# Relation layers of a graph network: slot fills issued in two blocks, inverse counts loaded for two groups at a time

### What is the reference?

```python
def _fast_rgcn_layer(x, src, tgt, edge_type, W_r, root_r, bias_r):
    N, d = x.shape
    R = W_r.shape[0]                                    # 16
    seg = tgt * R + edge_type
    msg = x[src]
    agg = segment_sum(msg, seg, num_segments=N * R).reshape(N, R, d)
    cnt = segment_sum(ones, seg, num_segments=N * R).reshape(N, R, 1)
    agg = agg / clip(cnt, 1.0, None)
    out = einsum('nrd,rdo->no', agg, W_r)
    return out + x @ root_r + bias_r
```

### Which lines change?

The order of TensorE's instructions in a pair: quads 0 to 3 of pair j+1 now stand together ahead of the eight `gathered` matmuls of pair j, and quads 4 and 5 with the spares together ahead of its `filled` matmuls. The loads of the inverses: eight places of two groups, a semaphore for each, each reloaded when the means of its pair are done. The matmuls and the bytes are the same.

```diff
-    s_wi = [p.sem("inverses") for _ in range(2)]
+    s_wi = [p.sem(f"inverses{k}") for k in range(TP)]
...
-        def inverses(h, rows, n):
-            e.dma_start(t.winv[h][:, 0:n, :], d["winv"][rows].rearrange("g r w -> g (r w)")
-                        .partition_broadcast(P)).then_inc(s_wi[h], 16)
+        def inverses(j, rows):
+            at = 2 * j % BATCH
+            e.dma_start(t.winv[j // HALF][:, at:at + 2, :], d["winv"][rows].rearrange("g r w -> g (r w)")
+                        .partition_broadcast(P)).then_inc(s_wi[j], 16)
...
                     pull(j % G_AHEAD, bass.ds(i * TP + (j + G_AHEAD), 1))
-                    if j == HALF:
-                        e.wait_ge(s_ev, i * TURN + (EV0 + l * NG + BATCH))
-                        inverses(0, bass.ds(i * TURN + TURN, BATCH), BATCH)
-                e.wait_ge(s_ev, i * TURN + (EV0 + l * NG + TURN))
-                inverses(1, bass.ds(i * TURN + (TURN + BATCH), BATCH), BATCH)
+                    e.wait_ge(s_ev, i * TURN + (EV0 + l * NG + 2 * j + 2))
+                    inverses(j, bass.ds(i * TURN + (TURN + 2 * j), 2))
...
                 for j in range(h * HALF, h * HALF + pairs):
+                    if fills:
+                        for c in range(4):
+                            quad(turn, j + 1, c)
                     for tile in range(GT):
-                        if fills:
-                            quad(turn, j + 1, tile)
                         gathered(turn, j, tile)
                     if h and fills:
                         apply(turn, h - 1, BATCH, j % HALF)
+                    if fills:
+                        for c in range(4, 6):
+                            quad(turn, j + 1, c)
+                        spares(j + 1, PIECES * (j - first))
                     for tile in range(SLOT_TILES):
-                        if fills and tile < 2:
-                            quad(turn, j + 1, GT + tile)
-                        elif fills and tile == 2:
-                            spares(j + 1, PIECES * (j - first))
                         filled(turn, j, tile)
...
         def means(l, turn, h, pairs, ahead):
-            e.wait_ge(s_wi[h % 2], turn * 16 + 16 * (l * (TURNS + 1) + h // 2 + 1))
             for j in range(h * HALF, h * HALF + pairs):
+                slot = j % TP
+                e.wait_ge(s_wi[slot], turn * 16 + 16 * (l * len(range(slot, PAIRS, TP)) + j // TP + 1))
```

More of the change, by code:

```diff
@@ L1794, in _ @@
         weights(0)
-        for h in range(2):
-            inverses(h, slice(h * BATCH, h * BATCH + BATCH), BATCH)
+        for j in range(TP):
+            inverses(j, slice(2 * j, 2 * j + 2))
         for j in range(G_AHEAD):
@@ L1807, in _ @@
                     pull(j % G_AHEAD, bass.ds(i * TP + (j + G_AHEAD), 1))
-                    if j == HALF:
-                        e.wait_ge(s_ev, i * TURN + (EV0 + l * NG + BATCH))
-                        inverses(0, bass.ds(i * TURN + TURN, BATCH), BATCH)
-                e.wait_ge(s_ev, i * TURN + (EV0 + l * NG + TURN))
-                inverses(1, bass.ds(i * TURN + (TURN + BATCH), BATCH), BATCH)
-            g0 = (TURNS - 1) * TURN
+                    e.wait_ge(s_ev, i * TURN + (EV0 + l * NG + 2 * j + 2))
+                    inverses(j, bass.ds(i * TURN + (TURN + 2 * j), 2))
             for j in range(TP + RP - G_AHEAD):
@@ L1817, in _ @@
                 pull(j % G_AHEAD, slice(n + G_AHEAD, n + G_AHEAD + 1))
[L1818 to L1823, removed]
+                if n + TP < PAIRS:
+                    e.wait_ge(s_ev, EV0 + l * NG + 2 * n + 2)
+                    inverses(j % TP, slice(2 * (n + TP), 2 * (n + TP) + 2))
             if not last:
-                for h, g1 in ((0, TURNS * TURN + BATCH), (1, NG)):
-                    e.wait_ge(s_ev, EV0 + l * NG + g1)
-                    inverses(h, slice(h * BATCH, h * BATCH + BATCH), BATCH)
+                for n in range(PAIRS - TP, PAIRS):
+                    e.wait_ge(s_ev, EV0 + l * NG + 2 * n + 2)
+                    inverses(n % TP, slice(2 * (n % TP), 2 * (n % TP) + 2))
                 e.wait_ge(s_ga, (l + 1) * PAIRS * FILLS)
```

### What did one profiled run look like?

One profiled execution on the slowest core, in us unless ns is written; L12 is line 12 of the kernel. 1 busy time (PEld: TensorE's weight loads), 2 busy tenths in 40 slices (PEclk: granted clock), 3 DMA queues, 4 the chain that ended last, 5 costly groups with the idle time before them and its releaser, 6 DMA issues.

```text
span 3873.9 us, 81894 instructions
## 1 busy us (share of the span) xinstructions
PE 3129.2 (81%) x25480; PEld 1714.4 (44%) x25481; DVE 2245.8 (58%) x7982; ACT 1382.0 (36%) x3073; POOL 1219.2 (31%) x1250
## 2 busy tenths in 40 slices
PE   3212666666879999599999998999999988999998
PEld 1111333333445555344445455454454544554545
DVE  6767888888465452255555554555555545555555
ACT  0323787777323220122223233322333332232332
POOL 1011000000000000155555553555555535555554
PEclk9556898888989999799999998999999999999999
DMA  0001100000110111433433433433434344334332
GB/s 22 0 24 46 38 36 36 34 37 36 44 55 28 42 52 43 144 112 107 125 107 111 122 111 105 124 108 109 124 111 123 96 126 124 107 111 123 110 118 86
DMA packets 164629, 320.94 MB, mean 83 GB/s; under 512 B 33105, under 2 KB 127676, under 8 KB 154924
## 3 DMA queue, kind: packets, MB, share of 16 engines
q1 hardware_dynamic: 123532, 231.88, 18.6%
q0 software_dynamic: 40992, 87.70, 8.7%
HBM read 274.51 MB, written 44.96 MB: 82 GB/s over the span
## 4 chain that ended last, share of the span: by engine, by line
PE 44%; issue 4%; DMA 3%; DVE 3%; another core or an unknown queue 2%; POOL 1%; ACT 1%; DVEq 0%; SPq 0%; POOLq 0%; ACTq 0%
PE psum L1957 14%; PE psum L1944 10%; PE psum L1921 8%; PE psum L1968 8%; DMA arena<-pair,arena 3%; PE psum L1934 1%; PE psum L1928 1%; DVE arena L2128 1%; POOL arena L1861 1%; DVE arena L2138 1%; DVE arena L2132 1%; DVE arena L2167 1%; PE psum L1895 0%; PE psum L1902 0%
## 5 line engine op out<-in xcount | busy, mean ns | idle before, releaser
L1861 POOL DMA_INDIRECT arena<-pair,arena x1212 | 1167.3, 963 | 1081.3 <-PE psum L1957 488.8
L2138 DVE SCALAR_TENSOR_TENSOR arena<-psum,arena,work 128x320 f32<-128x320 f32 x606 | 330.3, 546 | 802.0 <-PE psum L1957 649.9
L1957 PE MATMUL psum<-arena 128*128 128x320 f16 x3939 | 693.1, 302 | 2.7 <-issue 1.1
L1944 PE MATMUL psum<-arena 128*128 128x320 f16 x2424 | 548.5, 309 | 117.2 <-DVE arena L2128 55.9
L1921 PE MATMUL psum<-arena 128*32 128x256 f16 x7272 | 536.7, 286 | 32.1 <-issue 27.6
L2071 ACT ACTIVATE arena<-psum 128x1024 f16<-128x1024 f32 x303 | 310.0, 1023 | 607.2 <-PE psum L1921 370.1
L2074 ACT ACTIVATE arena<-psum 128x512 f16<-128x512 f32 x303 | 180.8, 597 | 897.0 <-remote 673.5
L1091 PE MATMUL psum<-arena,h 128*128 128x512 f16 x1750 | 482.9, 382 | 18.8 <-DMA h<-h 18.8
L2132 DVE TENSOR_SCALAR arena<-arena 128x320 f16<-128x320 f16 x2121 | 496.8, 302 | 0.0
L1968 PE MATMUL psum<-arena 128*128 128x160 f32 (+1 forms) x2496 | 410.5, 312 | 13.3 <-DVE arena L2138 12.2
L1957 PEld LDWEIGHTS psum<-arena 128*128 128x128 f16 x3939 | 311.8, 98 | 222.0 <-issue 70.4
(11 more groups left out here) (258 smaller groups left out, 3331.8 us busy)
## 6 DMA issues: line engine op xcount, KB each, us to landing
work<-winv SPq DMA_DIRECT2D x75, 1280.0 KB
arena<-pull SPq DMA_DIRECT2D x303, 224.0 KB
pull<-rows SPq DMA_DIRECT2D x101, 224.0 KB
arena<-pair,arena POOLq DMA_INDIRECT x1212
h<-work SPq DMA_DIRECT2D x12, 640.0 KB, 3.3
h<-h POOLq DMA_DIRECT2D x12, 640.0 KB, 7.4
pair<-arena SPq DMA_DIRECT2D x12, 256.0 KB
x_pad<-arena SPq DMA_DIRECT2D x1, 1600.0 KB, 7.3
```

The lines of the kernel that those rows point to most:

```text
L1861: e.indirect_dma_start(out=t.msg[:, j, k].rearrange("p h f -> p (h f)"), out_offset=None, in_=d[f"pair_{l}"].rearrange("n h f -> n (h f)") ...
L1944: m = e.matmul(p.psum[:, 0, 0:KEYS], t.msg[:, j % TP, tile, half, :], t.oh[:, j % 2, tile, :], start=(tile == 0 and half == 0), stop=(tile ...
L1957: m = e.matmul(p.psum[:, 1, 0:KEYS], t.smsg[:, j % 2, tile, half, :], t.soh[:, j % 2, tile, :], start=(tile == 0 and half == 0), stop=(til ...
L2138: e.scalar_tensor_tensor(t.agg[h % 2][:, :, k % BATCH, :], p.psum[:, k % 2, 0:KEYS].rearrange("p (r w) -> p r w", r=REL), t.back[:, l:l + ...
```

### How long did it take before?

| What | Value |
|---|---|
| Time, median of 3 runs (lowest to highest) | 3896.57 us (3882.83 to 3896.75) |
| Profiled execution, its own time | 3875.62 us |
| Span of that execution | 3873.9 us |
| Granted TensorE clock, mean of the core | 0.92 of full speed |
| PE busy / DVE / ACT / POOL, whole span | 3129.2 / 2245.8 / 1382.0 / 1219.2 us |
| Window 1600 to 3874 us (the relation layers): PE / DVE / ACT / POOL busy | 2071.8 / 1181.4 / 681.8 / 1167.3 us of 2274 |
| Granted clock and DMA share, 2400 to 2800 us | 0.97 and 0.38 (111 GB/s) |
| First quads of two successive pairs start at | 2503.06 and 2509.51 us |
| The same late stall in two successive turns of eight pairs starts at | 2564.09 and 2622.05 us |

### What was predicted before the run?

The prediction took TensorE to set the pace in the relation stage; 333 us from fewer alternations and about 115 us from inverses loads, less some gather waits, were put at 440 us saved: 3460 us, between 3370 and 3620 us.

### Did it help?

Run time went down by 3.8%.

| | before | after |
|---|---|---|
| Time, median of 8 runs (lowest to highest) | 3884.41 us (3878.52 to 3896.75) | 3737.92 us (3730.15 to 3741.35) |
| Ratio to before, 95% interval | | 0.9617 (0.9602 to 0.9633) |
| Span of the profiled execution | 3873.9 us | 3734.2 us |
| PE busy, whole span | 3129.2 us | 2832.6 us |
| A pair, mean (local pairs 4 to 92 of each layer, end of sums to end of sums) | 7.17 us | 6.67 us |

The change saves 146 us; 440 us were forecast. From the page of the kernel after: what is busy, the head of the chain that ended last, and the groups of instructions that matter (columns as on the page of before). The gathers' row answers to the earlier trace rows.

The account below looks back on a forecast made before the run.

Parts of the forecast that it names:

- Alternating narrow fills with wide sums: TensorE, relation stage: each alternation costs about 0.22 us; seven a pair become two, saving 1.1 us.
- Times 303 pairs that is 333 us: TensorE, relation stage: 1.1 us saved in each of 303 pairs shortens the kernel by 333 us.
- GpSimd needs 5.0 us for the four gathers of a pair: GpSimd: four gathers of 0.96 us with pauses of 0.30 us take 5.0 us of a new 5.3 us pair.
- The gathers are released only two pairs ahead: Gathers, released by TensorE's sums: landings have less time, so some of the gain returns as waits; no size of its own.
- The wait of 3.45 us that ends with no engine: Chain in each turn of eight pairs: read as the load of inverses for eight groups, issued only four pairs ahead.
- Smaller loads save 3 of the 6 us that each turn loses: Loads of inverses: 3 of 6 us saved in each of 38 turns, about 115 us.
- A pair of 5.6 us on average and 3460 us in all: Whole kernel: a pair averages 5.6 us against 7.05, saving 440 us over 303 pairs, for 3460 us.

Follow-up runs that it names:

- the fill blocks alone: The kernel before with only TensorE's order of after, its inverses still in loads of eight groups with two semaphores: 3801.89 us, ratio 0.9774.
- the inverses part alone: The kernel after with TensorE's order of before (one quad ahead of each tile), keeping only the new loads of inverses: 3742.26 us, ratio 0.9633.

### Why was the prediction wrong?

**Main cause.** In the kernel before, TensorE set the pace of an undisturbed pair, 6.46 us. After the change GpSimd's gathers do: four gathers with 0.3 us between them are 4.7 us, and then GpSimd pauses for about 1.8 us, so that the average pair stays at some 6.6 us, whatever TensorE saves (measured 6.67 us; the middle pair 6.49). The pause is there because TensorE's completions are held back while gathers are issued back to back: its semaphores arrive about 1.0 us after the last issue of such a run, and the next gather, which waits for one of them, starts 0.77 us behind. With one gather in place of four for each pair, and all matmuls kept, a pair took 5.35 us and the kernel 3346.7 us. With all the work kept, but the waits within and between the gathers of four pairs taken out, so that sixteen follow each other, the kernel took 4617.1 us. The gain of 146 us is what the loads of inverses for two groups bring: with them alone the kernel took 3742.3 us, against 3737.9 us with both parts. Why a gather holds TensorE's completions is open.

**Step by step.**

- Alternating narrow fills with wide sums costs 0.22 us, and five alternations fewer save 1.1 us a pair: right. With the fill blocks alone, undisturbed pairs went from 6.46 to 5.35 us, and with one gather in place of four nearly all pairs of the changed kernel took that.
- Times 303 pairs that is 333 us: wrong. It took the whole saving of an engine for a saving of the kernel. Alone the blocks brought 85 us; on top of the inverses part they brought 4 us, which is within the scatter, because the next limit stands at 6.6 us and not at 5.3 us.
- GpSimd needs 5.0 us for the four gathers of a pair, of a new pair of 5.3 us: this is the step that failed. The sum of issues was right (4 x 1.25 us), but the prediction left out the pause that follows it, 1.8 us once in every pair (1.76 to 2.01 us). A pause of 1.96 us in the middle case stood in the trace before, too, ahead of a pair's third gather. It looked like a wait for TensorE's sums, which faster sums would shorten, and in part it was: at 6.46 us a pair and 4 x 0.96 + 3 x 0.30 = 4.74 us for the gathers, GpSimd had 1.7 us to wait in any case. What could not be shortened was the late semaphore, and its sign stood in that trace as well, over 0.5 us late in 42% of the pairs.
- The gathers are released only two pairs ahead, so some of the gain comes back as waits for them: the sign was right, the reason was not. Released one pair earlier they landed 7.1 us before their use, and the kernel gained only 34 us: a pair still took 6.59 us, because VectorE got the sums late all the same.
- The wait of 3.45 us that ends with no engine was read as the load of inverses: a misreading. It is VectorE (its adds) that waits at 2564.09 for the last relation matmul of the batch. That matmul ends at 2564.25 by its record, its semaphore comes at 2567.53, and GpSimd ends an issue at 2566.56, 0.97 us before. No load of inverses was under way: one had landed at 2546.2, the next was issued at 2570.7.
- Smaller loads save 3 of the 6 us that each turn loses, 115 us: near the 145 us measured with the inverses part alone, by another way than the one given, so the nearness is partly luck. The large loads did not come late; they delayed the gathers of the pair behind them, from 1.26 to 4.18 us from issue to landing, and four smaller loads issued together kept part of that (3.41 us, the kernel 3796.5 us). That this delay is all that the stalls were is argued, not tried by itself.
- A pair of 5.6 us on average and 3460 us in all: with the pause in, a cycle of gathers is 4 x 0.96 + 3 x 0.30 + 1.83 = 6.57 us; 303 pairs at 0.50 us less (6.67 measured, 7.17 before) are 152 us, near the measured gain of 146 us.

### What carries over to other kernels?

When a change takes time from the engine that sets the pace, look for the engine whose cycle comes next, and count its pauses as well as its work: a pause that always has the same length (1.8 us here) does not shrink when its releaser gets faster. Compare the end of an instruction with the start of its first consumer; where they lie 2 us apart and the consumer is free, the semaphore is late, and the question is what the rest of the core does in that time. And large background loads are to be cut and spread where small transfers on the critical path share the DMA engines, even if the loads themselves are never late.

### What did the runs show of the hardware?

- While GpSimd issues indirect DMAs back to back (0.95 us each, 0.3 us apart), completions of TensorE get through late or hardly at all. In pairs with four gathers the semaphore of the sums was 2.3 us late in the middle case and 3.4 us at the 95% mark, about 1.0 us after the last issue; in a run of sixteen gathers one that was due at about 2501.2 us came at 2519.24 us, 18 us late. A single gather for each pair delayed nothing (0.02 us at most in 95% of the pairs).
- TensorE goes on for a while, then nearly stands still as well: in that run of sixteen it started 18 more matmuls behind the one whose semaphore was owed, the last at 2505.13 us, and then ten single ones up to 2518.52 us, most of them 0.7 to 2.1 us apart. The granted clock of TensorE was 0.80 of 2.4 GHz on average in that kernel, 0.92 in the kernel before.
- Going from matmuls of 128 columns of weights to 32 and back costs TensorE 0.22 us here: a pair took 6.46 us with seven such round trips and 5.35 us with two.
- What holds the completions is open. In the kernel after, the middle time from the end of an instruction to its semaphore is 0.01 us for ScalarE and VectorE and 1.64 us for TensorE, so theirs are not held; and it was not tried with gathers of another size or a direct DMA from GpSimd. The Trainium skill (SBUF — State Buffer, two separate sides) has TensorE never wait for another engine at the SBUF. These runs show that its completions do wait while GpSimd issues gathers; at what place, they do not tell.
